# Opening phase as ordered steps, first K projection per token tile, pair sums in two groups, weight residues in place

## The edit

The opening's work on x becomes steps in the same lists, in a new order. The scales are loaded ahead of the last x tile, and Q and K codes of group 1 ahead of the rope tables; VectorE multiplies the scales before it finishes the normalization, no longer before the low parts. The first K products are issued tile by tile (`first_k`), 128 columns each, as soon as that tile's low part is there. Fourteen unused multiplies (`warm.a`) go ahead of the first transposes and eight (`warm.z`) between attention and feed-forward. In groups 0 and 1 the four products of K, Q and V are summed as two pairs, whose starts ScalarE scales; an added step joins the pairs, on GpSimd for K and on VectorE for Q and V. High parts of feed-forward weights have seven buffers instead of three, one apart from the attention's memory, and low parts are written over the weights themselves. The order of the later steps is new as well.

```diff
-SM_BUFS, SUM_BUFS, UNIT_BUFS = 3, 6, 3
+SM_BUFS, SUM_BUFS, UNIT_BUFS = 3, 6, 7
...
+CHAINED_FROM = {K: 2, Q: 2, V: 2}
+
+
+def runs_of(g, w):
+
+    return [(0, 1, 2, 3)] if g >= CHAINED_FROM[w] else [(0, 1), (2, 3)]
+
+
+def is_scaled(g, w, kb):
+    return kb in [run[0] for run in runs_of(g, w)]
+
+
+def is_last(g, w, kb):
+    return g >= CHAINED_FROM[w] and kb == KB - 1
 
...
+    load_x.0@0 load_x.1@0 load_x.2@0 load_small.scales@0 load_x.3@0 load.K@0 load.Q@0 load.V@0 load.Q@1 load.K@1
+    load_small.rope_k@0 load_small.rope_q@0 load.K@2 load.V@1 load_small.mask@0 load.Q@2 load.V@2 load.K@3 load.O@0
+    load_small.own@0 load.Q@3 load.V@4 load.V@3 load.K@4 load.Q@4 load.V@5 load.Q@5 load.O@1 load.K@5 load_ffn@2
...
+    center_x.2@0 convert.K@0 convert.Q@0 convert.V@0 add_pairs.K@0 convert.Q@1 convert.K@1 cosine.Q@0 sine.K@0
+    cosine.K@0 rope_sum.K@0 convert.K@2 add_pairs.K@1 cosine.K@1 convert.Q@2 normed.0@0 cosine.Q@1 sine.K@1 normed.1@0
...
+    root_x.0@0 root_x.1@0 x_hi.0@0 root_x.2@0 root_x.3@0 x_hi.1@0 x_hi.2@0 x_hi.3@0 scaled.K0@0 scaled.K2@0
+    scaled.Q0@0 scaled.Q2@0 scaled.V0@0 scaled.V2@0 swap.K@0 scaled.K0@1 swap.Q@0 scaled.K2@1 convert.V@1 scaled.Q0@1
...
+    look.0@0 moment.0@0 variance.0@0 look.1@0 inverse.0@0 moment.1@0 center_x.0@0 variance.1@0 look.2@0 inverse.1@0
+    scale_up.q@0 moment.2@0 look.3@0 variance.2@0 moment.3@0 scale_up.kv@0 variance.3@0 inverse.2@0 center_x.1@0
+    inverse.3@0 center_x.3@0 x_lo.0@0 x_lo.1@0 x_lo.2@0 x_lo.3@0 summed.K1@0 summed.K3@0 summed.Q1@0 summed.Q3@0
+    summed.V1@0 add_pairs.Q@0 summed.V3@0 summed.K1@1 sine.Q@0 summed.K3@1 add_pairs.V@0 summed.Q1@1 rope_sum.Q@0
+    summed.Q3@1 masked.0@0 add_pairs.Q@1 summed.V1@1 masked.1@0 masked.2@0 summed.V3@1 recip.0@0 add_pairs.V@1
+    summed.K1@2 summed.K2@2 sine.Q@1 summed.K3@2 recip.1@0 masked.3@0 summed.Q1@2 recip.2@0 summed.Q2@2 rope_sum.Q@1
...
+    warm.a@3 warm.a@5 warm.a@6 warm.a@13 warm.a@1 warm.a@2 warm.a@4 warm.a@12 warm.a@11 warm.a@7 warm.a@9 warm.a@10
+    warm.a@8 warm.a@0 turn_x.0@0 turn_x.1@0 turn_x.2@0 turn_x.3@0 first_k.0@0 first_k.1@0 first_k.2@0 first_k.3@0
+    project.Q0@0 project.Q1@0 project.Q2@0 project.Q3@0 project.V0@0 project.V1@0 project.V2@0 project.V3@0
+    project.K0@1 project.K1@1 project.K2@1 project.K3@1 project.Q0@1 project.Q1@1 project.Q2@1 turn_v@0 project.Q3@1
+    scores.0@0 project.V0@1 scores.1@0 project.V1@1 project.V2@1 scores.2@0 project.V3@1 project.K0@2 scores.3@0
...
+    out.1@6 out.2@6 turn.3@7 values.0@7 values.1@7 out.3@6 out.0@7 out.1@7 out.2@7 out.3@7 warm.z@1 warm.z@5 warm.z@6
+    warm.z@0 warm.z@3 warm.z@2 warm.z@7 warm.z@4 z.turn@0 unit.0@0 unit.1@0 unit.2@0 unit.3@0 turn_h.0@0 unit.4@0
+    turn_h.1@0 unit.5@0 unit.6@0 unit.7@0 turn_h.2@0 unit.8@0 unit.9@0 turn_h.3@0 unit.10@0 unit.11@0""")
...
+        with ExitStack() as loaded:
+            codes_in = loaded.enter_context(nc.sbuf_tensor("codes_in", [P, 2, CODES], I32))
+            gate = loaded.enter_context(nc.sbuf_tensor("gate", [P, KB * FFN], F32))
+            up = loaded.enter_context(nc.sbuf_tensor("up", [P, KB * FFN], F32))
+        down_lo = sb("down_lo", [P, 2 * CODES], F32R)
+        gate_lo = sb("gate_lo", [P, KB * FFN], F32R)
+        up_lo = sb("up_lo", [P, KB * FFN], F32R)
...
+        w_hi_early = sb("w_hi_early", [P, KB * CHUNK], F32R)
+        w_hi_late = sb("w_hi_late", [P, UNIT_BUFS - 1, KB * CHUNK], F32R)
...
+        def hi_of(i):
+            slot = i % UNIT_BUFS
+            return w_hi_early[:] if slot == 0 else w_hi_late[:, slot - 1]
+
+        def lo_of(u):
+
+            w, j = UNITS[u]
+            if w == "down":
+                f, n = DOWN_BLOCKS[j]
+                return down_lo[:, f * HID:(f + n) * HID]
+            c, n = CHUNKS[j]
+            return (gate_lo if w == "gate" else up_lo)[:, KB * c:KB * (c + n)]
+
...
+            if i >= UNIT_BUFS:
+                eng.wait_ge(unit_done, SPLIT[i - UNIT_BUFS] + 1)
+            elif i in (1, 2):
...
-            ops.tensor_tensor(w_lo[:, slot, 0:n], src, w_hi[:, slot, 0:n], ALU.subtract).then_inc(w_lo_set[slot], 1)
+            ops.tensor_tensor(lo_of(u), src, hi_of(i)[:, 0:n], ALU.subtract).then_inc(w_lo_set[slot], 1)
...
+                if dst is up:
+                    sp.wait_ge(xn_turned, TT)
...
+                if i == 0:
+                    act.wait_ge(scales_set, 2)
...
+            def scale_up(at):
+                dve.wait_ge(scales_in, 16)
+                if at == "q":
+                    nc.vector.tensor_scalar(q_sc, q_sc, -HD ** -0.5 / X_UP, None, ALU.mult).then_inc(scales_set, 1)
+                if at == "kv":
+                    kv_sc = scales[:, KB * NH:KB * (NH + 2 * NKV)]
+                    nc.vector.tensor_scalar(kv_sc, kv_sc, 1.0 / X_UP, None, ALU.mult).then_inc(scales_set, 1)
...
+            def first_k(t):
+
+                if t == 0:
+                    pe.wait_ge(code_conv[K], 1)
+                pe.wait_ge(xt_lo_set, t + 1)
+                at = slice(t * P, (t + 1) * P)
+                wk = codes[:, 0, CODE_FIRST[K]:CODE_LAST[K]].rearrange("p (k d) -> p k d", d=HD)
+                for kb in range(KB):
+                    for xx in (xt_hi, xt_lo):
+                        last = nc.tensor.matmul(product_bank(kb)[:, at], wk[:, kb], xx[:, kb, at], start=xx is xt_hi,
+                                                stop=xx is xt_lo)
+                    if t == TT - 1:
+                        last.then_inc(pj_done, 1)
+
+            def keep_warm():
+
+                nc.tensor.matmul(bank[0][:, 0:P], ident[:], ident[:], start=True, stop=True)
```

More of the change, by code:

```diff
@@ L49 @@
 SWAPS = 2
[L51 to L64, removed]
+CHAINED_FROM = {K: 2, Q: 2, V: 2}
[5 more added lines that the diff above has]
+    return g >= CHAINED_FROM[w] and kb == KB - 1
 PRODUCTS = [(g, w, kb) for g in range(NKV) for w in (K, Q, V) for kb in range(KB)]
-RUNS = [(g, w, run) for g in range(NKV) for w in (K, Q, V) for run in runs_of(w)]
+RUNS = [(g, w, run) for g in range(NKV) for w in (K, Q, V) for run in runs_of(g, w)]
 RUN_AT = {(g, w, kb): r for r, (g, w, run) in enumerate(RUNS) for kb in run}
-SCALED_UP_TO = [sum(is_scaled(w, kb) for g, w, kb in PRODUCTS[:i + 1]) for i in range(len(PRODUCTS))]
-SUMMED_UP_TO = [sum(not is_scaled(w, kb) and not is_last(w, kb) for g, w, kb in PRODUCTS[:i + 1])
+SCALED_UP_TO = [sum(is_scaled(g, w, kb) for g, w, kb in PRODUCTS[:i + 1]) for i in range(len(PRODUCTS))]
+SUMMED_UP_TO = [sum(not is_scaled(g, w, kb) and not is_last(g, w, kb) for g, w, kb in PRODUCTS[:i + 1])
                 for i in range(len(PRODUCTS))]
@@ new lines @@
+ACT_STEPS = in_order("""
+    root_x.0@0 root_x.1@0 x_hi.0@0 root_x.2@0 root_x.3@0 x_hi.1@0 x_hi.2@0 x_hi.3@0 scaled.K0@0 scaled.K2@0
+    scaled.Q0@0 scaled.Q2@0 scaled.V0@0 scaled.V2@0 swap.K@0 scaled.K0@1 swap.Q@0 scaled.K2@1 convert.V@1 scaled.Q0@1
+    scaled.Q2@1 copy_v@0 scaled.V0@1 convert.V@2 exp.0@0 scaled.V2@1 swap.K@1 scaled.K0@2 swap.Q@1 exp.1@0 scaled.Q0@2
+    exp.2@0 exp.3@0 copy_pt.0@0 swap.K@2 scaled.V0@2 copy_pt.1@0 copy_pt.2@0 convert.V@3 exp.0@1 convert.V@4
+    scaled.K0@3 exp.1@1 swap.Q@2 copy_pt.3@0 scaled.Q0@3 exp.2@1 exp.3@1 copy_v@1 copy_o.1@0 copy_pt.0@1 swap.K@3
+    copy_pt.1@1 scaled.V0@3 exp.0@2 copy_pt.2@1 copy_pt.3@1 swap.Q@3 convert.V@5 scaled.K0@4 exp.1@2 exp.2@2 exp.3@2
+    scaled.Q0@4 copy_v@2 copy_pt.0@2 swap.K@4 copy_pt.1@2 copy_o.1@1 exp.0@3 copy_pt.2@2 scaled.V0@4 copy_pt.3@2
+    exp.1@3 exp.2@3 swap.Q@4 copy_v@3 scaled.K0@5 copy_o.1@2 scaled.Q0@5 exp.3@3 copy_pt.0@3 scaled.V0@5 copy_pt.1@3
+    copy_pt.2@3 swap.Q@5 copy_pt.3@3 scaled.K0@6 swap.K@5 exp.0@4 exp.1@4 copy_v@4 exp.2@4 scaled.Q0@6 copy_pt.0@4
+    convert.V@6 copy_pt.1@4 copy_pt.2@4 exp.3@4 copy_o.1@3 exp.0@5 swap.K@6 scaled.V0@6 exp.1@5 copy_pt.3@4 exp.2@5
+    convert.V@7 swap.Q@6 copy_v@5 scaled.K0@7 copy_pt.0@5 copy_pt.1@5 exp.3@5 copy_pt.2@5 scaled.Q0@7 copy_o.1@4
+    exp.0@6 exp.1@6 copy_pt.3@5 swap.K@7 exp.2@6 exp.3@6 swap.Q@7 scaled.V0@7 copy_v@6 copy_pt.0@6 copy_o.1@5
+    copy_pt.1@6 copy_pt.2@6 exp.0@7 exp.1@7 exp.2@7 copy_pt.3@6 copy_o.1@6 copy_v@7 exp.3@7 copy_pt.0@7 copy_pt.1@7
+    copy_pt.2@7 copy_pt.3@7 table.Sqrt@0 copy_o.0@7 copy_o.1@7 split_hi.7@0 z.hi@0 split_hi.4@0 y.root@0 table.Silu@0
+    silu.0@0 split_hi.6@0 h_hi.0@0 silu.1@0 split_hi.10@0 silu.2@0 h_hi.1@0 y.keep@0 h_hi.2@0 silu.3@0 split_hi.11@0
+    h_hi.3@0""")
@@ new lines @@
+DVE_STEPS = in_order("""
+    look.0@0 moment.0@0 variance.0@0 look.1@0 inverse.0@0 moment.1@0 center_x.0@0 variance.1@0 look.2@0 inverse.1@0
[4 more added lines that the diff above has]
+    summed.K1@2 summed.K2@2 sine.Q@1 summed.K3@2 recip.1@0 masked.3@0 summed.Q1@2 recip.2@0 summed.Q2@2 rope_sum.Q@1
+    summed.Q3@2 weigh.0@0 masked.0@1 summed.V1@2 recip.3@0 summed.V2@2 masked.1@1 summed.V3@2 weigh.1@0 summed.K1@3
+    recip.0@1 summed.K2@3 recip.1@1 summed.K3@3 sine.Q@2 masked.2@1 masked.3@1 summed.Q1@3 rope_sum.Q@2 recip.2@1
```

(165 more changed lines are left out.)

106 lines of the change are left out of this document (17 added, 89 removed).

## The program it belongs to

```python
def reference(x, q_codes, q_scales, ..., ln_w, gate_w, up_w, down_w):
    # x (2, 512, 512); 32 query heads, 8 K/V heads, head size 128
    a = layernorm(x)
    q, k, v = (a @ dequant(codes, scales) for each of q, k, v)   # (codes - 8) * scale per 128 input rows
    q, k = rope(q), rope(k)
    p = softmax(q k^T / sqrt(128) + causal mask)
    x = x + (p v, heads joined) @ dequant(o_codes, o_scales)
    n = layernorm(x); n = n * rsqrt(mean(n * n) + 1e-5) * ln_w
    return x + (silu(n @ gate_w.T) * (n @ up_w.T)) @ down_w.T     # inner size 1,792
```

## The kernel as it stood

| | |
|---|---|
| median time | 197.96 us (197.36 to 198.57, 2 runs) |
| profiled execution | 199.01 us, of which the span of the slowest core (core 6) is 197.2 us |
| spans of cores 0 to 7 | 192.9, 194.6, 192.9, 195.0, 191.9, 193.0, 197.2, 197.1 us |
| mean granted TensorE clock of cores 0 to 7 | 0.991, 0.982, 0.991, 0.982, 0.991, 0.991, 0.956, 0.949 |
| busy on core 6 | PE 168.5 (85%), DVE 153.9 (78%), ACT 104.6 (53%), POOL 88.7 (45%) |

### Profiler output for the unedited kernel

The page is one execution under the profiler, slowest core; times in us unless marked ns, Lnnn a source line. Parts: engine busy times, 40 slices in busy tenths (PEclk is TensorE's granted clock), DMA queues, the critical chain, the costliest instruction groups (busy, mean ns, idle before and its releaser), DMA issues.

```text
span 197.2 us, 2941 instructions; the slowest of 8 cores (191.9 to 197.2 us)
## 1 busy us (share of the span) xinstructions
PE 168.5 (85%) x860; PEld 103.0 (52%) x860; DVE 153.9 (78%) x349; ACT 104.6 (53%) x234; POOL 88.7 (45%) x89
## 2 busy tenths in 40 slices
PE   0262949669999999999999998999999799999993
PEld 0140503415557557456556545655646246888982
DVE  2537687869999999899899887887977465987951
ACT  3050544596968586934957476573482190351700
POOL 2054649982847975994463981883320000000000
PEclk9999997999999999999999999999999998888887
DMA  6999982699999999999999998089928950000001
GB/s 172 211 281 324 291 269 58 98 270 314 322 320 295 318 329 316 304 285 296 311 336 336 332 344 289 32 248 221 304 78 248 337 163 0 0 2 3 2 0 53
DMA packets 8512, 42.96 MB, mean 218 GB/s; under 512 B 944, under 2 KB 1328, under 8 KB 4528
## 3 DMA queue, kind: packets, MB, share of 16 engines
q1 hardware_dynamic: 8496, 42.77, 71.4%
HBM read 42.50 MB, written 0.26 MB: 217 GB/s over the span
## 4 chain that ended last, share of the span: by engine, by line
PE 54%; DVE 7%; issue 3%; POOL 2%; DVEq 0%
PE bank L991 14%; PE bank L916 13%; PE bank L868 5%; PE bank L877 5%; PE bank L908 4%; PE bank L964 4%; PE bank L864 4%; PE bank L886 3%; DVE part L705 2%; POOL probs L438 2%; PE bank L894 1%; PE bank L999 1%; DVE acc L705 1%; PE bank L948 1%; DVE o_weights L730 1%
## 5 line engine op out<-in xcount | busy, mean ns | idle before, releaser
L438 POOL TENSOR_SCALAR probs<-probs,recips 128x256 f32<-128x256 f32 (+3 forms) x32 | 22.7, 715 | 29.2 <-DVE recips L722 28.9
L868 PE MATMUL bank<-xt_hi,codes 128*128 128x512 f16 x64 | 26.2, 409 | 10.9 <-DVE xt_lo L785 4.7
L916 PE MATMUL bank<-o_weights,o_sb 128*128 128x512 f32 x64 | 31.6, 599 | 0.0
L705 DVE SCALAR_TENSOR_TENSOR part<-bank,scales_sb,part 128x512 f32<-128x512 f32 x32 | 23.9, 748 | 6.6 <-PE bank L868 4.1
L395 POOL TENSOR_SCALAR codes<-codes_in 128x512 f16<-128x512 int32 (+1 forms) x17 | 21.4, 1257 | 15.6 <-DMA codes_in<-qkv_codes 14.6
L868 PE MATMUL bank<-xt_lo,codes 128*128 128x512 f16 x64 | 26.0, 407 | 0.0
L730 DVE SCALAR_TENSOR_TENSOR o_weights<-codes_in,o_scales_sb 128x512 f32<-128x512 int32 x32 | 22.9, 737 | 0.5 <-issue 0.3
L612 ACT ACTIVATE swapped<-acc 64x512 f32<-64x512 f32 x32 | 20.1, 628 | 5.2 <-DVE acc L701 3.7
L877 PE MATMUL bank<-roped 128*128 128x128 f32 (+3 forms) x64 | 21.8, 437 | 0.0
L701 DVE SCALAR_TENSOR_TENSOR part<-bank,scales_sb,part 128x128 f32<-128x128 f32 x64 | 18.1, 343 | 3.3 <-ACT part L580 1.3
L868 PEld LDWEIGHTS bank<-xt_hi,codes 128*128 128x128 f16 x64 | 6.4, 100 | 25.6 <-issue 5.8
(11 more groups left out here) (93 smaller groups left out, 333.1 us busy)
## 6 DMA issues: line engine op xcount, KB each, us to landing
codes_in<-qkv_codes SPq DMA_DIRECT2D x8, 1024.0 KB, 11.5
codes_in<-o_codes SPq DMA_DIRECT2D x8, 1024.0 KB, 9.7
o_scales_sb<-o_scales SPq DMA_DIRECT2D x8, 1024.0 KB, 12.8
codes_in<-qkv_codes SPq DMA_DIRECT2D x16, 256.0 KB, 7.2
codes_in<-down_w SPq DMA_DIRECT2D x1, 3584.0 KB, 13.6
gate<-gate_w SPq DMA_DIRECT2D x3, 1024.0 KB, 15.5
up<-up_w SPq DMA_DIRECT2D x3, 1024.0 KB, 18.3
up<-x SPq DMA_DIRECT2D x4, 256.0 KB, 3.1
```

Source lines behind the costliest of these rows:

```text
L438: last = ops.tensor_scalar(p, p, by, 1.0, ALU.mult, ALU.mult)
L705: last = nc.vector.scalar_tensor_tensor(out=dst, in0=src[:], scalar=by, in1=so_far, op0=ALU.mult, op1=ALU.add)
L868: last = nc.tensor.matmul(dst[:], wk[:, kb], xx[:, kb], start=xx is xt_hi, stop=xx is xt_lo)
L916: nc.tensor.matmul(y_bank[:], o_sb[:, g % 2, n * OWN:(n + 1) * OWN], o_weights[:, g % 2, n], start=False, stop=nn == NH - 1).then_inc(out_ ...
```

## Expected

The prediction took VectorE to set the pace in the opening and TensorE to have little slack from 35 to 150 us. An opening gain of 5 us gave 193.0 us, 2 us from the feed-forward 191.0, between 188.3 and 194.3.

## On the chip

Run time went down by 3.7%.

The kernel took 192.97 us in the median (190.14 to 193.34, 11 runs). Beside it, on the same chip, the kernel before took 198.93 us in the median of ten runs (197.36 to 219.33); 197.96 us is the median of the first two of them. The ratio is 0.9631, with a 95% interval of 0.9565 to 0.9698; it leaves out runs in which one die was slowed, as several on both sides were, so it stands lower than the quotient of the medians.

What follows compares the result with a forecast made beforehand.

Steps and rivals of the forecast that it cites:

- the 5 from the opening: Opening: K sum near 19 us and Q sum near 22 us, 4 to 5.5 us sooner, counted as 5.
- the 2 from the feed-forward: Feed-forward: earlier splits remove some idle time and multiplies may hold slow cores' clock; 2 us counted, giving 191.0 us.
- the scales hold up the low parts: Opening, VectorE: with scales landed and multiplied earlier, the low parts come about 3.5 us sooner.
- first K products may follow tile by tile: Opening, TensorE: K products run tile by tile behind the low parts, all four in PSUM near 15.5 us.
- the pairs are nearly neutral: Opening sums: two pairs take one K eviction off VectorE; the join costs a step of the same order.
- 5 us of opening reach the end: Middle, 35 to 150 us: TensorE busy 108.74 of 115 us, nothing takes back the earlier start; 193.0 us.
- 2.6 us of idle time on core 0: Feed-forward: core 0, at clock 1.00, is idle 2.6 of 30 us; earlier splits remove some of it.
- multiplies ahead of the stage may hold the clock: Feed-forward: multiplies ahead may hold the clock on slow cores, core 6 being at 0.81; spans 197.2 against 192.9 us.
- late rope tables could eat the gain: Opening: rope tables, behind 1.28 MB of codes, come 4.7 us later; if they set scores' start, about 197 us.

## Looking back

### Why the prediction held in its time and missed in two of its terms

The main cause of the measured outcome is the opening: scores of the first group start sooner, and the rest of the attention follows at the old pace. In the median of the cores the first scores were masked at 37.92 us before and at 31.48 us after, 6.44 us sooner, and attention ended at 154.32 and 148.32 us, 6.0 us sooner. From the first scores to the end of attention it took 116.6 us before and 116.9 after (medians of the cores' differences). The kernel went from 197.96 us to 192.97 us, at a ratio of 0.9631 (0.9565 to 0.9698). The gain does not hang on the clock at the end: on another chip, where no core of either kernel had a mean clock under 0.97, the kernel after without its unused multiplies took 190.49 us against 195.92.

The opening gained in two places. The low parts of x, which TensorE's first K products need, were done 3.7 us sooner, and from the last of them to the first masked scores it took 17.5 us instead of 19.9 (medians of the cores' differences). With the scales put back in their old place that second stretch stayed at 17.5 us; with the sums in pairs taken out it grew to 21.1, and with the first K products held until all four low parts were done to 19.3.

That the forecast of 191.0 us came this near is in part luck. Of its 7 us, the 5 from the opening were 1 too few and the 2 from the feed-forward 1.4 to 1.8 too many.

- **That the scales hold up the low parts, and that moving them brings 3.5 us.** This held. The last low part was done at 17.82 us before and 14.12 after, 3.7 us sooner. Besides the wait for the scales, most of their first multiplication on VectorE went, which took 0.90 to 1.77 us before, on every core beside a conversion of codes on GpSimd, and 0.20 to 0.23 us after, with none beside it. With the scales put back behind the Q codes, first scores and the end of attention slipped by 3.4 and 3.0 us; with only the scales moved in the kernel before, its time fell from 195.92 to 192.69 us.
- **That first K products may follow tile by tile.** This held: with TensorE made to wait for all four low parts, first scores came 1.8 us later and attention ended 2.3 us later. The profiled executions, on the same chip, took 190.18 and 192.57 us.
- **That the pairs are nearly neutral, as the join costs what one eviction saves.** This failed. Without pairs the first scores came 3.55 us later than with them, at the same early start. The scores stand in TensorE's list, and their masking in VectorE's, behind the K and Q products of the next group, so it is not the first sum that counts but how fast 20 products get out of PSUM. Half of them now go through ScalarE instead of a quarter: from 22 to 34 us ScalarE of core 0 did 8.58 us of work with pairs and 4.74 without. Without pairs TensorE also fell to a granted clock of 0.57 to 0.86 in these 12 us on all eight cores. With pairs, in one profiled execution, it kept 1.00 on all of them; in a second one three cores fell to 0.86 and took no longer than the others from their last low part to their first masked scores (16.6 to 16.9 us against 15.7 to 17.6). So the clock is more likely the smaller part of the 3.55 us; the two were not separated. The three parts taken back singly cost 3.4, 3.55 and 1.8 us at the first scores, more than the 6.44 us in sum: the kernel without pairs kept an order of steps made for pairs, so 3.55 us is what taking them out costs there. What they would bring alone in the kernel before was not run.
- **That 5 us of opening reach the end.** The mechanism was right and the size low: 6.0 us, since the term was read from the Q sum (5.0 us sooner) and not from the first scores (6.4).
- **That 2 us come from the feed-forward.** This failed. From the end of attention to the result it took 35.51 us before and 34.87 us after on a core at full clock, and 39.19 against 38.96 us on a core at 0.81: 0.2 to 0.6 us. One basis of the term, 2.6 us of idle time on core 0 between 162 and 192 us, was misread: its last multiply ends at 189.8 us, and up to there TensorE was idle for only 0.45 us. The windows cut where the result is added, core 0 before and core 7 after, show what the earlier splits could win:

```profile
162.00:189.83 27.83, 27.38 (x133) 21.79 (x131) 22.33 (x20) 9.55 (x11) 0.00 (x0) 1.00 0.00 1
...
162.00:182.74 20.74, 20.70 (x109) 17.14 (x107) 15.43 (x15) 6.84 (x10) 0.00 (x0) 1.00 0.00 0
```

  The other basis was that multiplies ahead of the stage may hold the clock. The eight unused ones did not keep it from falling to 0.81, since six of the eight cores of the profiled execution fell to it, against two before. A core at 0.81 takes 4 us longer in this stage, and this is where the median, 192.97 us, lies 2 us above the forecast of 191.0: of the eleven times, the three from 190.14 to 190.59 us come from executions with no core under a mean clock of 0.96, and the seven from 192.54 us on have cores at 0.938 to 0.957. On a chip where no core of after fell so far, the same kernel took 190.44 us.
- **That late rope tables could eat the gain.** They did not. They are asked for behind two more loads of codes, but on core 4 the Q table, asked for at 7.67 us, landed 13.0 us later; the Q sum is complete at 22.39 us, and the multiplication with the table starts at 22.94 us, when GpSimd is done with its conversions.

### What to carry to other kernels

Look in the opening for a small transfer whose only reader stands in front of work that doesn't need it: a 98 KB load of scales, in an engine's fixed order, cost 3.4 us at the first scores and 3.0 us at the end of attention. Where TensorE's results leave PSUM through one engine at the start, share them out evenly between two engines even at the price of an added join, and judge it by the first step that needs several of them, not by the first sum. Before counting idle time in a window as something to win, see that the window ends where the work ends. When the middle is full and unchanged, a start gained is gained at the end, nearly microsecond for microsecond.

### What the runs showed of the hardware

The multiplication of 128 x 128 scales on VectorE took 0.90 to 1.77 us on the eight cores of before and 0.20 to 0.23 us on those of after. In before it ran beside GpSimd's conversion of the Q codes, as the timeline of core 6 shows:

```profile
13.90 2.60 POOL L395 TENSOR_SCALAR codes<-codes_in 128x2048 f16<-128x2048 int32 x2 [2.20 <-DMA codes_in<-qkv_codes]
14.11 1.77 DVE L780 TENSOR_SCALAR scales_sb<-scales_sb 128x128 f32<-128x128 f32 x1 [2.96 <-DMA scales_sb<-scales]
```

In after GpSimd was idle at that time. The Trainium skill (SBUF — State Buffer, section "SBUF: two separate sides") says that VectorE, in its modes that use two ports or with two inputs in SBUF, and GpSimd have a pair of ports in common, that whichever starts first holds it for a whole instruction, and that the other is blocked. The trace agrees with the blocking, though no run shows the mode of this multiplication: a conversion of 2,048 columns takes 1.90 us where it stands alone, so the first of these two ends near 15.80 us, and the multiplication, begun at 14.11 us, ends at 15.88 us. On all eight cores it ends 0.08 us behind the conversion.

In the feed-forward the granted clock was 0.81 on some cores and 1.00 on others of the same execution, and the 18 multiplies of the last unit took 4.74 us there against 4.20.
